# A cross-attention and expert layer: mask products moved to the front, epsilon put into the statistics, last products ordered by pair

## What was changed

The mask is loaded ahead of the query and key matrices on ScalarE's queue, and VectorE makes its first row ahead of the statistics of x. Of ten idle blocks of 128 columns in the front, two stay; two mask products of 500 columns stand in place of the others. The second pair's q goes behind the first scores. `turn_ctx` is split by sequence: its first half goes ahead of the third scores, its second half behind them. The rows of `ctxT` have a pitch of 1024 elements in both memories, of which 1000 are moved. The statistics of the last two normalisations get a third group of three values, written once, whose count is zero and whose third value holds epsilon times 128; the addition of epsilon behind them is left out, and with it the factor 1 + 1e-8. For these, the pass that uses the mean waits for the same semaphore as GpSimd. The last two units' `down` products go pair by pair.

```diff
--- before.py
+++ after.py
@@ -22,6 +22,7 @@
 KC = 12
 KP = SK // KC
 KPC = KC // SC
+PITCH = 1024
 HID = 512
 NE = 8
 NX = NE + 1
@@ -46,7 +47,7 @@
 MATS1 = 2 * P + 2
 COLS = 2 + NE + NX * MC
 PV_ORDER = ((1, 0, 2), (0, 1, 2))
-WARM = ((4, 4, 4, 4, 4, 4, 4, 4, 2), (4,), (4, 2))
+WARM = ((4, 4, 4, 4, 4, 4, 4, 4, 2), (2,))
 SCALE = 1.0 / float(D) ** 0.5
 MASKED = -1.0e30
 LN_EPS = 1e-5
@@ -86,7 +87,8 @@
 
         X = sb("X_sb", [T2, NP, D])
         XB = sb("XB_sb", [T2, NP, D])
-        ctxT = sb("ctxT_sb", [P, NP, SC, 2, SN])
+        ctxT_rows = sb("ctxT_sb", [P, NP, SC, PITCH])
+        ctxT = ctxT_rows[:, :, :, 0:2 * SN].rearrange("d p c (b k) -> d p c b k", b=2)
         ctxN = sb("ctxN_sb", [P, NP, SC, KPC, 2, D])
         bq_rep = sb("bq_rep_sb", [P, P])
         bv_rep = sb("bv_rep_sb", [P, P])
@@ -107,9 +109,11 @@
         a2 = sb("a2_sb", [T2, NP, D])
         X1 = sb("X1_sb", [T2, NP, D])
         xn = sb("xn_sb", [T2, NP, D])
-        st0, st1, st2 = (sb(f"st{i}_sb", [T2, NP, 6]) for i in range(3))
+        st0 = sb("st0_sb", [T2, NP, 6])
+
+        st1, st2 = (sb(f"st{i}_sb", [T2, NP, 9]) for i in (1, 2))
         mv0, mv1, mv2 = (sb(f"mv{i}_sb", [T2, NP, 2]) for i in range(3))
-        ve0, ve1, ve2 = (sb(f"ve{i}_sb", [T2, NP]) for i in range(3))
+        ve0 = sb("ve0_sb", [T2, NP])
         rs0, rs1, rs2 = (sb(f"rs{i}_sb", [T2, NP]) for i in range(3))
         cq = sb("cq_sb", [P, NP])
         pmax = sb("pmax_sb", [P, NP, SC])
@@ -179,7 +183,8 @@
         xT_made, routed, el_made, comb_made = sem("xT_made"), sem("routed"), sem("el_made"), sem("comb_made")
         comb_turned, combT_made = sem("comb_turned"), sem("combT_made")
         upped, relued, downed, job_done = sem("upped"), sem("relued"), sem("downed"), sem("job_done")
-        ones_set, y_taken, summed, out_made = sem("ones_set"), sem("y_taken"), sem("summed"), sem("out_made")
+        ones_set, eps_set, y_taken, summed, out_made = \
+            sem("ones_set"), sem("eps_set"), sem("y_taken"), sem("summed"), sem("out_made")
 
         block = es.enter_context(nc.Block())
         ov = out.rearrange("(p b) i d -> p (b i) d", b=2)
@@ -187,7 +192,7 @@
         @block.sync
         def _(sp):
             def load_ctxT(p, c):
-                sp.dma_start(ctxT[:, p, c, :, :], ctxT_in[p, c]).then_inc(ctxT_here[p][c], 16)
+                sp.dma_start(ctxT_rows[:, p, c, 0:2 * SN], ctxT_in[p, c, :, 0:2 * SN]).then_inc(ctxT_here[p][c], 16)
 
             def load_ctxN(p, c):
                 sp.dma_start(ctxN[:, p, c, :, :, :], ctx[p, c]).then_inc(ctxN_here[p][c], 16)
@@ -252,9 +257,9 @@
                 pool.tensor_tensor(XB[:, p, :], X[:, p, :], beta_bc, ALU.add).then_inc(xb_made, 1)
             for p in range(NP):
                 pool.wait_ge(a_stat, p + 1)
-                pool.tensor_tensor(rs1[:, p:p + 1], ve1[:, p:p + 1], mneg[0:T2, 0:1], ALU.pow).then_inc(a_rstd, 1)
+                pool.tensor_tensor(rs1[:, p:p + 1], mv1[:, p, 1:2], mneg[0:T2, 0:1], ALU.pow).then_inc(a_rstd, 1)
                 pool.wait_ge(x1_stat, p + 1)
-                pool.tensor_tensor(rs2[:, p:p + 1], ve2[:, p:p + 1], mneg[0:T2, 0:1], ALU.pow).then_inc(x1_rstd, 1)
+                pool.tensor_tensor(rs2[:, p:p + 1], mv2[:, p, 1:2], mneg[0:T2, 0:1], ALU.pow).then_inc(x1_rstd, 1)
 
         @block.tensor
         def _(pe):
@@ -297,12 +302,11 @@
                               ctxT[:, p, c, b, :], start=False, stop=True)
                 last.then_inc(scored, 1)
 
-            def turn_ctx():
-
-                for b in range(2):
-                    for i in range(KPC):
-                        last = tr(nat_bank[b][0:KP, i * D:(i + 1) * D], ctxT[:, 0, 1, b, i * KP:(i + 1) * KP], ident[:, :])
-                    last.then_inc(nat_turned[b], 1)
+            def turn_ctx(b):
+
+                for i in range(KPC):
+                    last = tr(nat_bank[b][0:KP, i * D:(i + 1) * D], ctxT[:, 0, 1, b, i * KP:(i + 1) * KP], ident[:, :])
+                last.then_inc(nat_turned[b], 1)
 
             def turn_probs(p, c):
                 pe.wait_ge(exped, p * SC + c + 1)
@@ -355,29 +359,29 @@
             pe.wait_ge(mats1_in, 16)
             mm(Wqk_bank[:, 0:P + 2], WqT, WkT_b, start=True, stop=True)
             mm(Wqk_bank[:, 2 * P:2 * P + 2], WkT, bqk, start=True, stop=True).then_inc(setup_mm, 1)
-            warm(WARM[1], early_warm_bank)
+            pe.wait_ge(sel_made, 1)
+            mask_scores(0, 0)
             pe.wait_ge(ident_made, 1)
             turn_x0(0)
-            warm(WARM[2], early_warm_bank)
+            mask_scores(0, 1)
+            warm(WARM[1], early_warm_bank)
             pe.wait_ge(Wqk_made, 1)
             make_q(0)
             pe.wait_ge(Wk_bq_made, 1)
             turn_x0(1)
-            pe.wait_ge(sel_made, 1)
-            mask_scores(0, 0)
-            mask_scores(0, 1)
             mask_scores(0, 2)
-            make_q(1)
             mask_scores(1, 0)
             pe.wait_ge(q_made, 1)
             scores(0, 0)
+            make_q(1)
             mask_scores(1, 1)
             mask_scores(1, 2)
             make_cq()
             scores(0, 1)
+            pe.wait_ge(cq_made, 1)
+            turn_ctx(0)
             scores(0, 2)
-            pe.wait_ge(cq_made, 1)
-            turn_ctx()
+            turn_ctx(1)
             scores(1, 0)
             scores(1, 1)
             turn_probs(0, 0)
@@ -421,7 +425,7 @@
                 mm(UB[n % UR][:, 0:(p1 - p0) * T2], w[:, e, m * P:(m + 1) * P], xT[:, p0 * T2:p1 * T2], start=True, stop=True)\
                     .then_inc(upped, 1)
 
-            def down(n):
+            def down(n, pairs=range(NP)):
                 j, m = n // MC, n % MC
                 e, p0, p1 = JOBS[j]
                 if e == SPLIT + EARLY and m == 0:
@@ -429,7 +433,7 @@
                 pe.wait_ge(relued, n + 1)
                 if n == 0:
                     pe.wait_ge(w2_in, 16)
-                for p in range(p0, p1):
+                for p in (q for q in pairs if p0 <= q < p1):
                     h = H[:, n % HR, (p - p0) * T2:(p - p0 + 1) * T2]
                     w2 = w[:, e, HID + m * D:HID + (m + 1) * D]
                     if j == SHARED:
@@ -461,9 +465,8 @@
                     mm(out_bank[p][0:T2, 0:D], combT[:, p * T2:(p + 1) * T2], b2[:, :], start=True, stop=False)
 
             downs = 0
-            for n in range(UNITS + LAG):
-                if n < UNITS:
-                    up(n)
+            for n in range(UNITS):
+                up(n)
                 if n == ROUTE_AT:
                     route()
                 if n == 1:
@@ -474,10 +477,13 @@
                     turn_comb()
                 if n == BIAS_AT:
                     add_biases()
-                if n >= LAG:
+                if LAG <= n < UNITS:
                     down(n - LAG)
                 if n == 2:
                     proj(1)
+            for p in range(NP):
+                for n in range(UNITS - LAG, UNITS):
+                    down(n, [p])
 
         @block.scalar
         def _(act):
@@ -486,8 +492,8 @@
             def copy(dst, src):
                 return A(dst, src, ACT.Copy)
 
+            act.dma_start(mi[:, :], mask.rearrange("b o k -> (b o) k")).then_inc(mask_in, 16)
             act.dma_start(mats1[:, :], mats1_d).then_inc(mats1_in, 16)
-            act.dma_start(mi[:, :], mask.rearrange("b o k -> (b o) k")).then_inc(mask_in, 16)
             act.dma_start(b2[:, :], b2_d).then_inc(b2_in, 16)
 
             act.wait_ge(setup_mm, 1)
@@ -575,18 +581,22 @@
             V.memset(xn0T[:, :, :, SQ:HALF], 0.0).then_inc(gaps_set, 1)
             V.memset(mrow[:, :], 0.0).then_inc(mrow_set, 1)
             V.memset(combT[:, :], 1.0).then_inc(ones_set, 1)
-
+            V.memset(st1[:, :, 6:8], 0.0)
+            V.memset(st2[:, :, 6:8], 0.0)
+            V.memset(st1[:, :, 8:9], D * LN_EPS)
+            V.memset(st2[:, :, 8:9], D * LN_EPS * RMS_EPS).then_inc(eps_set, 1)
+
+            dve.wait_ge(mrow_set, 1)
+            dve.wait_ge(mask_in, 16)
+            mask_row(0)
             dve.wait_ge(x_in, 16)
             for p in range(NP):
                 own(V.bn_stats(st0[:, p, :], X[:, p, :]))
                 own(V.bn_aggr(mv0[:, p, :], st0[:, p, :]))
                 V.tensor_scalar(ve0[:, p:p + 1], mv0[:, p, 1:2], LN_EPS, None, ALU.add).then_inc(x0_stat, 1)
             norm_x0(0)
-            dve.wait_ge(mrow_set, 1)
-            dve.wait_ge(mask_in, 16)
-            mask_row(0)
+            mask_row(1)
             norm_x0(1)
-            mask_row(1)
             mask_row(2)
             dve.wait_ge(zeros_set, 1)
             dve.wait_ge(mats1_in, 16)
@@ -621,12 +631,13 @@
                 V.tensor_scalar(o1[:, p, :], OM[p][:, 0:D], rinv[:, p:p + 1], None, ALU.mult).then_inc(o1_made, 1)
 
             def tail1(p):
+                dve.wait_ge(eps_set, 1)
                 dve.wait_ge(bvo_made, 1)
                 dve.wait_ge(projected, p + 1)
```

(15 more changed lines are left out.)

## What the kernel has to compute

```python
def _layernorm(x, axis=-1, eps=1e-05):
    m = jnp.mean(x, axis=axis, keepdims=True)
    v = jnp.var(x, axis=axis, keepdims=True)
    return (x - m) / jnp.sqrt(v + eps)
...
        q = Q @ Wq + bq
        k = K @ Wk + bk
        v = V @ Wv + bv
        scores = jnp.einsum('bqd,bkd->bqk', q, k) * scale
        scores = jnp.where(pad_mask == 0, jnp.float32(-1000000000.0), scores)
        w = jax.nn.softmax(scores, axis=-1)
        out = jnp.einsum('bqk,bkd->bqd', w, v)
        out = out @ Wo + bo
        out = _layernorm(out, g0, beta0)
...
        var = jnp.mean(jnp.square(hidden_states), axis=-1, keepdims=True)
        normed = hidden_states * jax.lax.rsqrt(var + 1e-08) * norm_weight
        shared = jnp.maximum(normed @ sw1 + sb1, 0.0) @ sw2 + sb2
        probs = jax.nn.sigmoid(flat @ router_w.T)
        scores, idx = jax.lax.top_k(probs, TOPK)
        # comb: the two scores over their sum, for the 8 experts
        h = jnp.maximum(jnp.einsum('td,edh->teh', flat, ew1) + eb1[None, :, :], 0.0)
        eo = jnp.einsum('teh,eho->teo', h, ew2) + eb2[None, :, :]
        routed = jnp.einsum('teo,te->to', eo, comb)
        return shared + routed.reshape(b, s, -1)
...
    x = x + xattn(_layernorm(x), ctx_1024, ctx_1024, mask, ...)
    x = x + ffn(_layernorm(x), ...)
```

## Where the time went without the edit

| | before |
|---|---|
| time, median of 3 runs (lowest to highest) | 65.25 us (65.07 to 65.34) |
| profiled execution: time; span of its slowest core | 64.62 us; 62.9 us |
| spans of the eight cores | 61.7 to 62.9 us |
| granted TensorE clock, all cores | 1.000 |
| TensorE products busy | 58.0 us (92%) |
| VectorE, ScalarE, GpSimd busy | 28.1, 30.7, 6.9 us |
| the chain that ended last | PE 64%, DMA 19%, DVE 5%, SPq 3%, issue 3% |
| loads | 11.20 MB in 4143 packets, to about 37 us |

### Its profile

One profiled execution on the slowest core, in us unless ns is written; L12 is line 12 of the kernel. 1 busy time (PEld: TensorE's weight loads), 2 busy tenths in 40 slices (PEclk: granted clock), 3 DMA queues, 4 the chain that ended last, 5 costly groups with the idle time before them and its releaser, 6 DMA issues.

```text
span 62.9 us, 1265 instructions; the slowest of 8 cores (61.7 to 62.9 us)
## 1 busy us (share of the span) xinstructions
PE 58.0 (92%) x456; PEld 47.2 (75%) x456; DVE 28.1 (45%) x96; ACT 30.7 (49%) x81; POOL 6.9 (11%) x21
## 2 busy tenths in 40 slices
PE   3999999996989999889999999999999999999940
PEld 1347427341867689768999999999999999799930
DVE  3389104595854976630662098000980071001730
ACT  0622421069210588026888868887555555525500
POOL 5863000000000503300321000000000000000000
PEclk9999999999999999999999999999999999999999
DMA  0798999989999999999999950000000000000002
GB/s 0 244 219 169 304 352 321 267 279 363 343 273 346 339 295 356 331 331 344 354 339 315 323 201 31 0 0 10 0 0 0 0 0 0 0 0 0 0 0 73
DMA packets 4143, 11.20 MB, mean 178 GB/s; under 512 B 477, under 2 KB 1190, under 8 KB 4138
## 3 DMA queue, kind: packets, MB, share of 16 engines
q1 hardware_dynamic: 3840, 10.91, 54.8%
q10 hardware_dynamic: 298, 0.22, 1.1%
HBM read 11.01 MB, written 0.11 MB: 177 GB/s over the span
## 4 chain that ended last, share of the span: by engine, by line
PE 64%; DMA 19%; DVE 5%; SPq 3%; issue 3%; POOL 1%; ACT 1%; DVEq 0%
PE S_ps L421 23%; DMA ctxT_sb<-in_ctxT_dram 19%; PE O_ps L441 17%; PE S_ps L441 6%; PE O_ps L325 5%; PE S_ps L296 3%; SPq L190 3%; PE S_ps L436 2%; PE S_ps L311 2%; PE S_ps L461 1%; ACT PT_sb L487 1%; POOL rs_sb L257 1%; PE S_ps L333 1%; PE O_ps L351 1%; PE O_ps L346 1%
## 5 line engine op out<-in xcount | busy, mean ns | idle before, releaser
L541 ACT ACTIVATE H_sb<-S_ps,mats_sb 128x112 f32<-128x112 f32 (+1 forms) x52 | 20.1, 389 | 11.4 <-PE S_ps L421 9.3
L421 PE MATMUL S_ps<-xT_sb,w_sb 128*128 128x112 f32 (+1 forms) x104 | 22.8, 302 | 0.0
L441 PE MATMUL O_ps<-w_sb,H_sb 128*112 128x128 f32 x96 | 17.3, 276 | 0.0
L421 PEld LDWEIGHTS S_ps<-xT_sb,w_sb 128*128 128x128 f32 x104 | 15.7, 191 | 0.2 <-ACT xT_sb L524 0.2
L441 PEld LDWEIGHTS O_ps<-w_sb,H_sb 128*112 128x112 f32 x96 | 13.4, 178 | 0.3
L597 DVE TENSOR_REDUCE pmax_sb<-S_ps 128x1 f32<-128x500 f32 x6 | 4.1, 678 | 6.7 <-PE S_ps L296 6.6
L296 PE MATMUL S_ps<-ctxT_sb,qT_sb 128*56 128x500 f32 x24 | 6.1, 597 | 0.5 <-DMA ctxT_sb<-in_ctxT_dram 0.5
L325 PE MATMUL O_ps<-ctxN_sb,PT_sb 125*64 125x128 f32 x96 | 6.1, 276 | 0.2 <-ACT PT_sb L487 0.2
L650 DVE SCALAR_TENSOR_TENSOR acc_sb<-O_ps,comb_sb,acc_sb 112x128 f32<-112x128 f32 x10 | 3.5, 351 | 6.1 <-PE O_ps L441 5.8
L325 PEld LDWEIGHTS O_ps<-ctxN_sb,PT_sb 125*64 125x64 f32 x96 | 5.2, 137 | 1.2 <-issue 0.6
L267 PE MATMUL S_ps<-idle_sb 128*128 128x512 bf16 (+1 forms) x12 | 5.0, 572 | 1.1 <-DVE idle_sb L573 1.1
(11 more groups left out here) (106 smaller groups left out, 54.8 us busy)
## 6 DMA issues: line engine op xcount, KB each, us to landing
w_sb<-in_w_dram SPq DMA_DIRECT2D x8, 512.0 KB, 16.1
ctxT_sb<-in_ctxT_dram SPq DMA_DIRECT2D x6, 500.0 KB, 8.3
ctxN_sb<-in_ctx_dram SPq DMA_DIRECT2D x3, 512.0 KB, 13.6
ctxN_sb<-in_ctx_dram SPq DMA_DIRECT2D x4, 256.0 KB, 14.2
w_sb<-in_w_dram SPq DMA_DIRECT2D x2, 256.0 KB, 13.5
rows_sb<-in_rows_dram SPq DMA_DIRECT2D x1, 168.0 KB, 13.0
mats_sb<-in_mats_dram SPq DMA_DIRECT2D x1, 151.0 KB, 13.0
mats_sb<-in_mats_dram ACTq DMA_DIRECT2D x1, 129.0 KB, 2.9
```

What stands on the lines that cost most here:

```text
L421: mm(UB[n % UR][:, 0:(p1 - p0) * T2], w[:, e, m * P:(m + 1) * P], xT[:, p0 * T2:p1 * T2], start=True, stop=True)\
L441: last = mm(bank[0:T2, i * D:(i + 1) * D], h, w2, start=(m == 0), stop=(m == MC - 1))
L541: A(H[:, n % HR, 0:(p1 - p0) * T2], UB[n % UR][:, 0:(p1 - p0) * T2], ACT.Relu, bias=b1[:, b:b + 1]).then_inc(relued, 1)
```

## Measured

The edit cost 7.0% of the run time.

The kernel after took 69.59 us (69.32 to 69.90) against 65.16 us (65.07 to 65.34) for the kernel before: ratio 1.070, 95% interval 1.065 to 1.075. It is 4.4 us slower.

What follows compares the result with a forecast made beforehand. The prediction took TensorE to bound the kernel, 58.0 us of a 62.9 us span. Its terms, 0.3 (front) + 0.35 (pair 0's tail) + 0.2 (end) = 0.85 us, took 65.25 to 64.4 us, range 63.9 to 65.0.

Steps and rivals of the forecast that it cites:

- the mask ahead of the matrices: Front, ScalarE's queue: loading the mask first costs about 0.5 us, covered by TensorE's idle products until 4.65 us.
- Half a microsecond in the front that should survive: Front, pair 0's first scores: start near 7.5 instead of 8.31 us, and about 0.5 us survives into the next ones.
- Aligned rows: Front, pair 1's second chunk: if it lands earlier, the front's gain is given back; 0.3 us, between nothing and 0.6 us.
- Pair 0's tail: Chain to TensorE's turn of pair 0: two one-column additions leave it, 0.18 us each with gaps; 0.35 us, all counting.
- The last products by pairs: End of the kernel: pair 0's final addition and store leave before TensorE ends, gaining 0.2 us.
- The strongest way to slower: Front: mask wait before x's statistics and context turn delay pair 0's exponentials, costing 0.5 us, giving 65.7 us; slower 0.04.

Runs made afterwards that it cites:

- the tail's two parts alone: The kernel before with only epsilon in the statistics and the last products by pairs: 64.38 us against 64.91 us, ratio 0.996.

## Review

### Why the prediction was wrong

The forecast was 64.4 us, 0.85 us faster; the kernel became 4.4 us slower.

**The step that failed first: the mask ahead of the matrices.** The prediction put the price of loading the mask first at 0.5 us on ScalarE's queue, hidden by TensorE's idle products until 4.65 us. It priced the issue, not the landing. Issued at 1.41 instead of 0.81 us, now behind the first 500 KB load of the turned context at 1.24 us, the matrices took 6.9 us to land instead of 2.9, and TensorE waited 3.69 us for them. That exchange of two loads is the main cause, and was shown alone: made on the kernel before, it took 69.06 us against 64.67 us (ratio 1.065, 1.055 to 1.074), as much as the whole change (1.070). Undone in the kernel after, it left a ratio of about 1.030. Whether the later issue, the context load ahead on the other queue or the mask ahead on its own queue held the matrices was not separated.

**What the prediction left out: TensorE's clock.** Behind the idle stretch the granted clock of the slowest core was 0.50, the 1.2 GHz level, from about 8 to 14.5 us, and the first scores took 1.92 instead of 1.05 us. With idle products kept up through the wait every core stayed at 1.000 with first scores of 1.05 us, and the kernel took 67.56 us (ratio 1.042), so about 1.8 us of the loss is this (1.2 to 2.4 by the intervals), or more, as those idle products outlasted the wait on six cores. The Trainium skill, TensorE: Matmul & The Clock Gate, section on what is actually happening, has the same two levels, 1.2 GHz after idling and 2.4 GHz after work. This case's trace agrees, with 0.50 and 1.00 in its windows.

**Idle products replaced by mask products.** The prediction put the removal of eight idle blocks at nothing, without a reason. The idle products were independent of every load; the mask products wait for the mask and for VectorE. With the loads' order and VectorE's order both put back, the kernel was still 3.0% slower than before (2.4 to 3.6%): on the cores where x landed late, TensorE idled 0.9 to 1.3 us ahead of the first mask product, and two of three such cores then took 1.92 and 1.58 us for their first scores and ended near 64.8 instead of 62.5 us. With TensorE's order and idle products also restored that was gone in the profiled execution, in one other execution a core's clock still read 0.974 (as 0.973 did in one of 18 executions of the kernel before), and that kernel's times were too scattered to size it. These causes overlap: either gap brings the slow stretch, so the ratios do not add up.

**Half a microsecond in the front that should survive.** The prediction had the change move mask products and the second q off the spot ahead of the first scores, to start these near 7.5 us and keep 0.5 us of that. With the loads' and VectorE's order put back the start came true on four cores (7.44 to 7.54 us), but the half microsecond did not survive. Moving the second q behind the first scores makes the product for the shift wait for it, and turning the context in two parts makes scores and turns alternate. Without any wait for a load, first to second scores took 2.83 us instead of 2.07, second scores to pair 1's first 3.24 instead of 2.89. With these two kept, the tail's gain included, and all else of the front undone, the kernel stood at 1.003 of before (1.000 to 1.006), against 0.996 for the tail's two parts alone on the kernel before: they cost about 0.4 us (0.1 to 0.8 by the intervals) instead of giving anything.

**Aligned rows, 0.3 us.** The prediction had rows at a pitch of 1024 elements bring pair 1's second chunk in earlier, and so give the front's gain back. The sign was wrong. The pitch, put on top of the tail's two parts, moved the ratio from 0.996 to 1.009, a cost of about 0.8 us (0.4 to 1.2), and in the profiled execution the slowest core waited 1.59 us for pair 1's second chunk. Why these loads are then later is open; no run here shows the mechanism. The late matrices do not come from it: with only the pitch taken out of the change, the time was 69.44 us. The 14.76 us that the prediction gave for this chunk's landing before stands in no row; the product that waited for it started at 14.81 us.

**Pair 0's tail, 0.35 us.** Epsilon in the statistics was to take two additions off the chain to TensorE's turn of pair 0. This held to the hundredth: from pair 1's first probability product to the first expert product 3.70 us before and 3.35 us after, and so within 0.01 us on seven of the eight cores. The wider statistics cost 0.02 us each (0.20 instead of 0.18 us), inside that.

**The last products by pairs, 0.2 us.** The sign was wrong here too: 0.09 us lost, from the last `up` to the last store's issue 2.26 us before and 2.35 us after. The prediction counted pair 0's final addition as serial, but TensorE had delivered pair 1 behind pair 0 only one product (two of the last twelve passes, 0.22 us) later, so that addition was already beside it. And the last twelve passes took 1.61 us instead of 1.47; that by pairs the last unit's product is wanted sooner after its activation is the likely reason, not one that a run shows. The tail's two parts together came to about 0.2 us, 0.996 of before (0.992 to 1.0005), in line with 0.35 less 0.09.

The strongest way to slower that was named, late exponentials at 65.7 us, was not what happened: on the slowest core 5.7 us were lost by the start of the second scores, and the stretches behind gave 0.5 us back.

### What to carry to other kernels

Ask of every load when it lands, not when it is issued, and what stands ahead of it on any queue. Here the small load that everything waits for did best issued first, ahead of the first bulk load and of the mask: 0.6 us of issue was 4.6 us of landing. Idle products that wait for nothing kept the clock at 1.000 here on all cores; work that waits for a load did not take their place. When a product is moved into a gap, follow its result one step further: a start 0.25 us ahead of before became 0.86 us behind, by a wait for the moved q and by alternating two kinds of product.

### What the runs showed that was not expected

- With a granted clock listed as 1.000, cores still ran slowly: core 0 of the kernel after took 1.92 us for four passes that take 1.05. The durations of a known shape are the surer sign.
- An idle gap of 0.88 us was followed by slow products on one core, a gap of 1.00 us was not on another.
- Rows of 1000 elements at a pitch of 1024 in both memories loaded no sooner than packed ones, and cost about 0.8 us.
- On core 4 a load of 129 KB that moved its packets within about a microsecond when issued at 0.81 us moved them over some four microseconds when issued at 1.41 us, with a stretch (5.0 to 5.5 us) in which neither queue moved more than a few.
- The statistics' final step takes 9 columns in 0.20 us and 6 in 0.18 us, so putting epsilon in as a third group is nearly free.
